# Sixteen groups through five overlapped stages: split weight loading, weight quantisation as steps, a step order for every kind of period, and another form of the GpSimd normalise

**Profile.** The page is one execution under the profiler, slowest core; times in us unless marked ns, Lnnn a source line. Parts: engine busy times, 40 slices in busy tenths (PEclk is TensorE's granted clock), DMA queues, the critical chain, the costliest instruction groups (busy, mean ns, idle before and its releaser), DMA issues.

```text
span 1407.9 us, 27832 instructions
## 1 busy us (share of the span) xinstructions
PE 1210.9 (86%) x10338; PEld 839.6 (60%) x10338; DVE 1095.4 (78%) x2838; ACT 872.3 (62%) x1684; POOL 773.5 (55%) x766
## 2 busy tenths in 40 slices
PE   0265767898989999898989899998989898989888
PEld 0143445575766757575757676675757576666565
DVE  3445758798988989898989888897989898766543
ACT  1032536585767677676758586676857585856554
POOL 4212141647465665747574757556475747465765
PEclk9755668999999999999999999999999999999999
DMA  5000000101010100101010101001010101000000
GB/s 165 18 16 12 16 12 16 26 16 34 17 33 16 24 18 11 39 9 34 16 34 16 34 16 33 11 10 38 9 33 16 34 1 34 15 9 15 9 8 9
DMA packets 63845, 32.68 MB, mean 23 GB/s; under 512 B 29280, under 2 KB 63072, under 8 KB 63328
## 3 DMA queue, kind: packets, MB, share of 16 engines
q1 hardware_dynamic: 63712, 30.90, 8.3%
HBM read 24.73 MB, written 4.19 MB: 21 GB/s over the span
## 4 chain that ended last, share of the span: by engine, by line
PE 43%; DVE 34%; ACT 8%; POOL 7%; issue 4%; SPq 3%; DMA 1%; POOLq 0%; DVEq 0%; ACTq 0%
PE py L643 9%; DVE gw L1111 4%; POOL xn L787 4%; PE pa L481 3%; DVE q_st L990 3%; PE pg L626 2%; SPq L354 2%; PE pa L445 2%; PE pa L469 2%; DVE am L1048 2%; PE pg L627 2%; PE pg L628 2%; PE pu L628 2%; PE pu L626 2%; PE pu L627 2%
## 5 line engine op out<-in xcount | busy, mean ns | idle before, releaser
L822 POOL TENSOR_TENSOR hu<-gw,us 128x512 f32<-128x512 f32 x256 | 328.8, 1291 | 361.2 <-DVE gw L1111 288.1
L643 PE MATMUL py<-wd_s,hu 128*128 128x128 f32 x2048 | 286.6, 285 | 2.5 <-ACT side L759 2.5
L643 PEld LDWEIGHTS py<-wd_s,hu 128*128 128x128 f32 x2048 | 268.4, 198 | 27.0 <-ACT side L759 3.8
L749 ACT ACTIVATE tg<-pg 128x512 f32<-128x512 f32 x256 | 153.1, 598 | 194.4 <-PE pg L628 194.4
L990 DVE TENSOR_REDUCE q_st<-pa 128x4 f16<-128x480 f32 x256 | 168.2, 657 | 75.5 <-PE pa L445 75.3
L1111 DVE SCALAR_TENSOR_TENSOR gw<-tg,pg 128x512 f32<-128x512 f32 x256 | 173.2, 677 | 58.9 <-ACT tg L749 57.1
L763 ACT ACTIVATE us<-pu 128x512 f32<-128x512 f32 x256 | 153.6, 600 | 8.6 <-PE pu L628 3.8
L787 POOL TENSOR_SCALAR xn<-x,mv,lnr 128x128 f32<-128x128 f32 x192 | 152.0, 804 | 5.1
L689 ACT ACTIVATE probs<-pa 120x512 f32<-120x512 f32 x256 | 138.8, 596 | 24.8 <-PE pa L469 23.6
L445 PE MATMUL pa<-kbd,qkht 128*128 128x480 f16 x256 | 103.0, 402 | 41.1 <-DVE q_st L990 21.8
L685 ACT ACTIVATE st_t<-pa 128x992 f16<-128x992 f16 x64 | 63.9, 999 | 84.6 <-PE pa L457 84.6
(11 more groups left out here) (185 smaller groups left out, 2663.2 us busy)
## 6 DMA issues: line engine op xcount, KB each, us to landing
xin<-in_x SPq DMA_DIRECT2D x16, 256.0 KB, 2.9
xres<-in_x SPq DMA_DIRECT2D x16, 256.0 KB, 3.0
kbd<-qkht SPq DMA_DIRECT2D x256, 7.5 KB
out_x<-acc SPq DMA_DIRECT2D x16, 256.0 KB, 4.0
ctxt_a<-in_ctx_t SPq DMA_DIRECT2D x16, 240.0 KB, 2.7
ctxt_b<-in_ctx_t SPq DMA_DIRECT2D x16, 240.0 KB, 3.4
ctxn_b<-in_ctx SPq DMA_DIRECT2D x16, 240.0 KB, 4.0
wd_s<-in_wd SPq DMA_DIRECT2D x1, 1024.0 KB, 6.7
```

The costliest lines, as they stand in the source:

```text
L643: mm = pe.matmul(py[:, j, :], hu[:, u % 3, j * S:(j + 1) * S], wd_s[:, u, :], start=(half == 0 and j == 0), stop=(half == 1), skip_group_c ...
L749: act.activation(tg[:, u % 2, :], pg[:, :], ACT.Tanh, scale=0.5 / WSCALE).then_inc(tg_done.sem, 1)
L822: pool.tensor_tensor(hu[:, u % 3, :], gw[:, u % 3, :], us[:, u % 3, :], ALU.mult)\
```

**Old kernel.**

| what | value |
|---|---|
| time of the profiled execution | 1409.71 us |
| its span | 1407.9 us |
| TensorE matmul busy | 1210.9 us (86%) |
| VectorE busy | 1095.4 us (78%) |
| ScalarE busy | 872.3 us (62%) |
| GpSimd busy | 773.5 us (55%) |
| chain that ended last, by engine | PE 43%, DVE 34%, ACT 8%, POOL 7% |
| issue of the first and last of the 16 stores (`out_x`) | 336.1 and 1405.2 us |
| TensorE's longest summed wait, 420 to 1160 us | `pb` (L511, transposes of `xq`) for `xq` (L1024): 25.2 us in 10 waits |

**Task.**

```python
x = x + xattn0(layernorm(x), ctx)   # 16 heads of 8; rms_norm of q and k; softmax(q k^T / sqrt(8)) v; Wproj, bias
x = x + ffn0(layernorm(x))          # weights rounded to {-1,0,1} * mean|w|, activations to 8 bits;
                                    # 128->512, depthwise conv over 3 rows, silu, 512->128
x = x + xattn1(layernorm(x), ctx)   # one head: bf = x w1^T + b; softmax(bf ctx^T / sqrt(128)) ctx; cat(x, .) w2^T + b
x = x + ffn1(layernorm(x))          # gate softmax over 8 experts of 256; every row takes every expert:
                                    # sum_e aff_e * (silu(x Wg_e) * (x Wu_e)) Wd_e
```

**Patch.** Four things change together. The loads are split: `x`, the identity, the q, k, v weights and their biases go on the SyncE queue first, the other 12 weights and the two expert weights on ScalarE's queue, into buffers of their own. VectorE clears the stacks that GpSimd cleared. The weight quantisation becomes five steps of a new stage `w`, run inside period 1 (the second). `TURNS` has a string per engine for each of the nine kinds of period, and the string of the full period (`nabdc`) is a new one too. The GpSimd normalise adds a negated mean where it subtracted the mean.

```diff
 TURNS = {
-    "pe": ("cacaccbacaccacaabdcbacacaabccdabcdacbndacaccbaabcbbaacaccnbacadcbbabbdccaccanbccaaccaaabcn"
-           "dbacdcabccnacanabcacccaabdccnabdccadbacbca"),
...
+    "pe": {
+        "n": "nnnnnnn",
+        "wna": "wnnaanaaaaaaaaaaaaaaaaawnaawnaawnaaawaaaaaaanaaaaaaaaa",
+        "nab": "baaaabaaabaaabbaaaababababaabaababbananabbaaabnbanabaabaabaabaabaabnabann",
...
+        "nabdc": ("bcadcacbaccacnacaccaaabaacadcbabccdbaaccabbaccbaacbabnadabcdbabccbacnaccabccnaacabacbccaadcabccd"
+                  "bacdacbacdnccccnabanacccdcbcacdbacca"),
...
+        "dc": "cccdcccccccccdcccccccccdccdcccccccdcdccdccdccccdcccccdccdcc",
+        "c": "cccccccccccccccccccccccccccccccccccccccccccccccc",
+    },
...
-        w_stage = h2[:, :, :].rearrange("p k t -> p (k t)")
+        wg_f = h2[:, :, :].rearrange("p k t -> p (k t)")
...
+        wu_f = moe[:, 0:4, :].rearrange("p k t -> p (k t)")
...
             for stage in TURNS[engine][kind]:
                 step = next(steps[stage])
-                if groups[stage] is not None:
-                    do[stage](step, groups[stage])
+                do[stage](step, groups[stage])
...
             sp.dma_start(xin[:, :, :], x_g[0]).then_inc(xin_in.sem, 16)
+            for dst, src in ((id_f[:, :], ident), (wq_s[:, :], wq)):
+                sp.dma_start(dst, src).then_inc(head_in.sem, 16)
             sp.dma_start(ctxt_a[:, :, :], ctxt_g[0]).then_inc(ctxa_in.sem, 16)
-            for dst, src in small:
-                sp.dma_start(dst, src).then_inc(small_in.sem, 16)
-            sp.dma_start(w_stage, wg).then_inc(wg_in.sem, 16)
+            for dst, src in ((wk_s[:, :], wkv[:, 0:D]), (wv_s[:, :], wkv[:, D:2 * D]), (bq_s[:, :], row(bq)),
+                             (bk_s[:, :], row(bkv[0:D])), (bv_s[:, :], row(bkv[D:2 * D])), (gq_s[:, :], row(gq)),
+                             (gk_s[:, :], row(gk))):
+                sp.dma_start(dst, src).then_inc(head_in.sem, 16)
...
-            sp.wait_ge(wg_used.sem, 1)
-            sp.dma_start(w_stage, wu).then_inc(wu_in.sem, 16)
...
-            pe.wait_ge(wabs_done.sem, 1)
-            pe.matmul(pb[:, 0:2], ones[:, :], wabs[:, :], start=True, stop=True).then_inc(wsum_done.sem, 1)
-            pe.wait_ge(setup_done.sem, 1)
+            pe.wait_ge(head_done.sem, 1)
...
                 pool.tensor_scalar(lnv[:, n, :], mv[:, n, :, 1], EPS_LN, 1.0, ALU.add, ALU.mult).then_inc(sig.sem, 1)
+                pool.tensor_scalar(lnm[:, n, :], mv[:, n, :, 0], -1.0, 1.0, ALU.mult, ALU.mult)
...
-                    ins = pool.tensor_scalar(dst[:, j, :], src[:, j, :], mv[:, n, j, 0:1], lnr[:, n, j:j + 1],
-                                             ALU.subtract, ALU.mult)
+                    ins = pool.tensor_scalar(dst[:, j, :], src[:, j, :], lnm[:, n, j:j + 1], lnr[:, n, j:j + 1],
+                                             ALU.add, ALU.mult)
...
-            for psum in (pa[:, :, :], pb[:, :], pg[:, :], pu[:, :], py[:, :, :]):
-                dve.memset(psum, 0.0)
-            dve.wait_ge(small_in.sem, 16 * 21)
+            dve.memset(k_st2[:, :, :, :, :], 0.0).then_inc(zero_done.sem, 1)
+            dve.memset(q_st2[:, :, :, :, :], 0.0)
...
             dve.wait_ge(pad_done.sem, 1)
+            dve.wait_ge(head_in.sem, 16 * 9)
...
+            dve.tensor_scalar(gg_s[:, :], gg_s[:, :], HD ** -0.5, None, ALU.mult).then_inc(head_done.sem, 1)
+            dve.wait_ge(head_done.sem, 1)
+
+            def do_w(step, g):
+                if step == "wabs":
+                    dve.wait_ge(rest_in.sem, 16 * 12)
...
```

More of the change, by code:

```diff
@@ L71 @@
-    "pool": ("accbabcbcbcccbdcabbacbacabcabaaccbcaddcbdaaacancdacbabbcdabcaccnadaccaaccaaccccbbccncabacn"
-             "bccacaadadacccancabcaadaacbccacbdncbacaana"),
+    "pe": {
+        "n": "nnnnnnn",
+        "wna": "wnnaanaaaaaaaaaaaaaaaaawnaawnaawnaaawaaaaaaanaaaaaaaaa",
+        "nab": "baaaabaaabaaabbaaaababababaabaababbananabbaaabnbanabaabaabaabaabaabnabann",
+        "nabd": "babbanaababnaaadbaandabadbbbdaabnaabadaaanadaaabbbbaabnaabaaadabaabndadbabaaabadbada",
+        "nabdc": ("bcadcacbaccacnacaccaaabaacadbcabccdbaaccabbaccbaacbabnadabcdbabccbacnaccabccnaacabacbccaadcabccd"
+                  "bacdacbacdnccccnabanacccdcbcacdbacca"),
+        "abdc": ("abcabaccacacaccadaaccbcaacabccadbccabacbdccbaacbcacbacdcadabcbcbacdbaccabacbdaacbcacbcaacaacbadb"
+                 "caccacbcaccbadcaadcbcacbadcca"),
+        "bdc": "cccccbdccdcdbddccbcdcbccccbbcbcccbccdcbccbcbccbbccdbbccbccbcbccbddcbcccbccbcccbdcbc",
+        "dc": "cccdcccccccccdcccccccccdccdcccccccdcdccdccdccccdcccccdccdcc",
+        "c": "cccccccccccccccccccccccccccccccccccccccccccccccc",
+    },
@@ new lines @@
+    "act": {
+        "n": "nnnnnnn",
+        "wna": "wnnnaaaaaaaaaaaaaaaanaanaaawawaanwaaaaaawaaanaaaaaaaaa",
+        "nab": "anaabbaaaababaaaabaabababbbaaaaababaanbaabaaabbabaabbnaanababaaaabnbabnna",
+        "nabd": "babaabnabanbaaaabbadbnnddaaababdabaaabaanbadabdabaabaabnabdaaabanbbdaaaaaadbaabdabad",
+        "nabdc": ("acccbbanacdacaccaccacaababadaccacabdbacccbaabcbacbanacbabdcbacbacnbaacccacbbcaacccdabdaabdccaanc"
+                  "cabacnccacnbaccndcdcbaaccdcbaccdaacb"),
+        "abdc": ("cbabcaacacaaccdcaaacaccbacabcbaaccdcacbdbcabaccbacaacbbccdbcbcacbdabaadccacdbacdbacaaccbcaaabacc"
+                 "cbdacacbacccaabcdacbcccaadcba"),
+        "bdc": "ccbdbcccddcdccbdccdccbccbccccbcccbcbcdbccccbbbcbcbccdbcbcbccbccbcdbcccbccdcbccbcdbc",
+        "dc": "ccccdccccccccdcccccccccdcccccccdcdcdcccdcdcccccccdccdccccdc",
+        "c": "cccccccccccccccccccccccccccccccccccccccccccccccc",
+    },
@@ new lines @@
+    "dve": {
+        "n": "nnnnnnn",
+        "wna": "wnnaanaaanaaaaaaaaaaaaanaaaaanaaaaaaaaaawawwnaaawaaaaa",
+        "nab": "abaaabaaabaaabaababbabaaaabanbabnabaabbaabaababnaababaaabnaaaabbnaannbbaa",
+        "nabd": "bbanababaaabbnaaaddbabbndnaadabbabaaddanaaabbadabaabnaaanbbaaaaabbaadbaadbaabaadbdaa",
+        "nabdc": ("acccbaccadaacabacanaabcacabcndbccacbcbabcaaacbcbabaadcaaccdbbabccnbcaccbaddaacacaaabcbccancbbcac"
+                  "aacbddnaacacccdncncbbccdccacadbcccaa"),
+        "abdc": ("abaccaaacccbcdccaacabaacbacadccbaccacadbbacbccbacbbcdcbbaacaaccdacbacbbcacbdcaaaabaccdaaccbcacdb"
+                 "bacdccaccabccaccaabadccabdcaa"),
+        "bdc": "cccddcbccddccbcdbcbccbccccbccccbbcbbccccbccccdbbbccbbccddcbcdbbcbccccbcccbbdccdbccc",
+        "dc": "ccddccccccccccccdcccccccccccdcccdccdccdcccccdcdcccccccdcdcc",
+        "c": "cccccccccccccccccccccccccccccccccccccccccccccccc",
+    },
@@ new lines @@
+    "pool": {
+        "n": "nnnnnnn",
+        "wna": "wnnaaaaaaaaaaaaaaaaanaawaawawaaaanaaaaaaawnanaaaaaaana",
+        "nab": "abbbbaaabbnaanbaaaababbabaaaaaaaanbbanaaaababbaaanaaaaaaabaabbaabnbnbbbaa",
+        "nabd": "bnadabbaabbaaadbnbaabnabanaananabaaadaaaaabaadabbabbabababadadbddnabaadbdaaaadbbbaaa",
+        "nabdc": ("cacbdcaaacaccaaccccbcnbdbccbcccaaabccacbbcnbbbaaacccacaccdbabbbcbacnabbaaccdandaacccccacabbacadc"
+                  "bdaddcccaccdaanabannaadbabacaaccccaa"),
+        "abdc": ("baaccaccaccaaaaaaccadcacbacabbcadababcaabadabbccaacccccddabadaccbaacacbccaabccdccacacbcaabcdccab"
+                 "bdbbcbbccaaccabccbdcacccbacad"),
+        "bdc": "cccdccbdbdbbdbcccccbccccbccddccccbbcbccbdcccdbcbbcccccbcdcccccbbbcccdcbdcbbccbcbcbc",
+        "dc": "cccccdcccccccdccccdcdcccdcddcccccccccdccccccddccccccdcccccc",
+        "c": "cccccccccccccccccccccccccccccccccccccccccccccccc",
+    },
@@ L129, in build_program @@
         mv = sb("mv", [128, 3, GB, 2])
-        lnr, lnv = sb("lnr", [128, 3, GB]), sb("lnv", [128, 3, GB])
+        lnr, lnv, lnm = (sb(n, [128, 3, GB]) for n in ("lnr", "lnv", "lnm"))
         half = sb("half", [128, GB])
@@ L159, in build_program @@
         tg = sb("tg", [128, 2, T])
-        gw, us, hu = (sb(n, [128, 3, T]) for n in ("gw", "us", "hu"))
+        moe = sb("moe", [128, 9, T])
+        gw, us, hu = moe[:, 0:3, :], moe[:, 3:6, :], moe[:, 6:9, :]
+        wu_f = moe[:, 0:4, :].rearrange("p k t -> p (k t)")
         acc, acc2 = sb("acc", [128, GB, D]), sb("acc2", [128, GB, D])
@@ L173, in bank @@
             return pa[:, BANK[key], :] if isinstance(key, str) else pa[:, key, :]
-        small_in = signal("small_in")
+        head_in, rest_in = signal("head_in"), signal("rest_in")
         wg_in, wu_in = signal("wg_in"), signal("wu_in")
         pad_done = signal("pad_done")
-        psum_clear = signal("psum_clear")
+        zero_done, head_done = signal("zero_done"), signal("head_done")
         wabs_done = signal("wabs_done")
         wsum_done = signal("wsum_done")
-        setup_done = signal("setup_done")
-        wg_hi, wg_used = signal("wg_hi"), signal("wg_used")
+        wmean_done, wint_done = signal("wmean_done"), signal("wint_done")
+        gate_hi, w_hi, w_lo = signal("gate_hi"), signal("w_hi", 2), signal("w_lo", 3)
+        kbd_clear = signal("kbd_clear")
         xin_in, xres_in, ctxa_in = signal("xin_in", 16), signal("xres_in", 16), signal("ctxa_in", 16)
```

(118 more changed lines are left out.)

18 lines of the change are left out of this document (2 added, 16 removed).

**Forecast.** Three limits in turn: loads and weight preparation until 36.16 us, waits between engines while filling, TensorE in full periods. Gains of 23 + 8 + 15 + 8 + 14 = 68 us gave about 1333 us, 1300 to 1368 in 8 of 10 cases.

**Outcome.** Run time went down by 5.1%.

The changed kernel takes 1330.89 us (median of 4 runs, 1328.85 to 1333.11) against 1401.61 us (4 runs, 1399.2 to 1408.97): a ratio of 0.9487, 95% interval 0.9446 to 0.9529. The spans differ by 80.9 us and the medians by 70.7; about 10 us of what the two traces show is variation from run to run. A longer execution of the kernel before goes with a lower mean granted clock of TensorE: 0.94 in those of 1399 us, 0.926 in the profiled one.

A forecast was written before the change was run, and what follows sets the result against it.

The forecast's parts named there:

- The head: Before the first statistics: with the loads split, they start near 13 us instead of 36.16, some 23 us earlier, all on the path.
- The normalise: GpSimd: if subtracting is slow, each normalise loses some 2 of 3.2 us; some 8 us while filling, mostly hidden in full periods.
- Orders of their own while filling: From 36 us to the first store, 300 us at low clock: step orders of their own should give 15 us.
- Draining: The periods behind the full ones: TensorE is busy 70 of 80 us there, so 8 us more to gain.
- The full period: Eleven full periods, TensorE busy 594 of 630 us, at most 6% left: 1 to 1.5 us gained in each, 14 us.

**Why the prediction was right in its time and too low for the full period.**

The largest part of the measured gain is in the full periods with all five stages, of which eleven lie between the first and the twelfth store: 77.1 us each before, 73.6 after, 38.5 of the 80.9 us by which the two traces differ. The new step order of the full period and the shorter GpSimd normalise cause it together. With both put back the kernel took 1384.24 us and the period 77.0; with the order alone put back 1347.04 and 75.1; with the normalise alone 1355.57 and 74.6; with neither 1330.89 and 73.6. Most of it is seen at full clock, where a period went from 75.5 to 72.8 us. The rest is fewer stretches at half clock. With both old, TensorE stood up to 2.5 us for the quantised input in each period, and behind this stall it ran in most of them for 3 to 7 us at a granted clock of 0.50. Filling that stall with ten useless matmuls, with nothing else of weight changed, took the kernel from 1384.24 to 1366.02 us and every full period to a clock of 0.99 or 1.00.

- **The forecast total.** 68 us were forecast (1333 us), and the medians differ by 70.7. That it came so near is in part luck: one term was too small by more than half, two were too large, and about 10 us of what the traces show is variation between executions.
- **The head, 23 us forecast.** The first statistics were to start near 13 us instead of 36.16; they start at 13.73, 22.4 us earlier. The nine small loads that they stand behind, on SyncE's queue with `x` and the context, are in by 13.1 us although 4 MB come in on the other queue. This step held by the trace; no run put the old loading back alone.
- **The normalise, 8 us forecast while filling, and in full periods hidden but for a part of one wait.** The forecast was that subtracting is the slow part, and that each normalise would lose some 2 us of its 3.2. The instruction went from 804 to 464 ns, so four of them lose 1.4 us (3.15 to 1.75). The direction held, the size was two thirds. With the old form alone put back, filling took 8.6 us more, as forecast, but the kernel 24.7: by the traces, 11.0 us more lay in full periods and 5.8 in draining, for which the forecast had nothing from the normalise.
- **Orders of their own while filling, 15 us forecast.** Putting the old order back in the periods of filling and draining made the stretch from the first statistics to the first store 9.0 us longer. This term was too large. The sum had 8 + 15 = 23 us there, and 16.0 were gained; the 9.0 and the 8.6 of the normalise sum to 17.6, so little was counted twice.
- **Draining, 8 us forecast.** Draining gained 3.9 us in all, and its order is worth 0.5 us of that (217.3 against 216.8 us); with the old normalise put back it took 222.6. With TensorE busy 70 of 80 us, the idle eighth was taken for something that an order could remove; the traces show that it did not.
- **The full period, 1 to 1.5 us in each of eleven, 14 us forecast.** This is the term that was mis-sized: it measured 3.5 us in each, 38.5 in all. TensorE was busy 594 of 630 us, and the prediction looked for the gain in the idle 6% alone, 4.4 us of a period, and named only the 2.5 us wait in it. Idle time fell by 10.4 us. But 28.1 of the 38.5 us are busy time: 799.4 us for 7108 matmuls before, 771.3 us for 7100 after. The granted clock of 0.97 in the window that was read stood for full speed in most of it and half speed for 3 to 7 us behind the stall, and slow matmuls count as busy. Nor is the busy time of a period at full clock fixed: it was 70.8 us in the one such period before and 69.6 us after, with the same matmuls.

How much of the full period is the clock can be bounded. With the stall filled, the period was 75.5 us instead of 77.0: 1.5 us by the clock alone, and without the ten useless matmuls (25.5 us in eleven periods) TensorE was busy for 776.2 us instead of 796.6. The same 75.5 us stands in the one period of the kernel without filling that happened to keep full clock. From there to the 72.8 us of the periods after that kept full clock, the new normalise alone brings 1.6 us, the new order alone 1.1 and both 2.7. The changed kernel still loses 0.8 us a period on average to two periods in which the clock fell (76.1 and 78.8 us). So of the 3.4 us between both old and both new, about 2.7 are seen at full clock and 0.7 is the clock, each from one trace.

The Trainium skill ("TensorE: Matmul & The Clock Gate", What's actually happening) says that the throttled state is the default and that activity releases it, with 1.2 and 2.4 GHz as the two levels. The trace agrees: the rows read 0.50 behind the stall and 1.00 once TensorE had worked for a while, and extra work that nobody needed kept the clock at 1.00.

What stays open: the kernel with all the other parts, but with the old order in full periods and the old normalise, was 17.6 us faster than the kernel before by the medians and 27.8 by the traces, of which the head is 22.5, filling 2.8, full periods 1.3 and draining 1.1. The executions of the kernel before range from 1398.57 to 1409.71 us, the longest being the one with the trace; they go with the granted clock, but in which part the shorter ones are shorter is not known. Nor is it shown why the clock falls in some periods of the changed kernel: twice it fell behind a wait of 1.0 us that the other periods have too, and a wait of more than 2 us for the quantised input began 9 us later.

**What to carry to other kernels.**

A granted clock of 0.97 over a long window is a question: cut the window finely, and look for the stall in front of each stretch at 0.50, because here that stall was worth more than its length and the slow matmuls after it counted as busy. Two changes that act on the same waits and the same clock need not add: put each back alone, and both, before either is credited. Compare periods at the same granted clock as well as means; here that told the clock from the rest. On a tuned pipeline, a cheap test of whether the clock matters is to put useless matmuls into the stall.

**What the runs showed of the hardware that was not expected.**

- GpSimd, 128x128 float32 with two per-partition scalars: subtract and multiply took 804 ns, add and multiply 464 ns, for the same data (192 of each). The first scalar comes from another tile too, the negated mean for the mean, and no run told this from the operation. Negating the mean first cost one more instruction of about 0.2 us.
- Ten extra matmuls of 512 columns, 2.3 us of TensorE's time in each of the full periods, made the kernel 18.2 us faster.
- VectorE's four scalings of the quantised input took 0.87 us in one full period before, with GpSimd idle beside them, and 2.87 us in the slow period after, with GpSimd's 128x512 instructions running beside them. Before (start, length, what):

```profile
417.84 0.87 DVE L1021 TENSOR_SCALAR xq<-xn,sc 128x128 f32<-128x128 f32 x4
```

and VectorE's rows in the slow period after:

```profile
596.62 2.87 DVE L1106 TENSOR_SCALAR xq<-xn,sc 128x128 f32<-128x128 f32 x4
599.52 0.87 DVE L1109 TENSOR_SCALAR xq<-xq,inv 128x128 f32<-128x128 f32 x4
```

and GpSimd's in the same stretch:

```profile
595.29 1.27 POOL L897 TENSOR_TENSOR moe<-moe 128x512 f32<-128x512 f32 x1
596.51 1.27 POOL L888 TENSOR_TENSOR xres_b<-xres,bp_s 128x512 f32<-128x512 f32 x1
597.74 1.27 POOL L897 TENSOR_TENSOR moe<-moe 128x512 f32<-128x512 f32 x1
603.97 1.27 POOL L897 TENSOR_TENSOR moe<-moe 128x512 f32<-128x512 f32 x1 [4.96 <-DVE moe L1196]
```

The three GpSimd instructions end at 599.0 us, and the next four VectorE scalings take 0.87 us again. The Trainium skill ("SBUF — State Buffer", Who interferes with whom) says that a VectorE `tensor_scalar` in its two-port mode and GpSimd take one pair of ports from each other, for a whole instruction at a time. The rows agree with that; no run here took the GpSimd work away to show it.
